# Swapping the stationary and the moving operand of a recurrent product in a four-layer chain

## The chip, the cores and the metric

The kernel runs on one core of a Trainium2 chip. The metric is device time in microseconds for one execution. Before the change it is 1146.39 us, the median of 3 runs (1146.38 to 1146.94).

## The reference, cut to what matters

Four layers are chained with residual additions over an input of batch 32, 128 time steps, 512 features:

```
x = x + L0(x, cond)      # a dense product, scaled per sample
x = x + L1(x, cond)      # a tanh recurrence
x = x + L2(x, cond)      # dense product plus a per-sample low-rank one
x = x + L3(x, cond)      # an LSTM
```

The change concerns L1, whose hidden state has 512 features:

```
xW = einsum('ntd,dh->nth', x, Wx) + b
next_h = tanh(prev_h @ Wh + xw)        # 128 times, one after the other
```

`prev_h` is [32, 512] and `Wh` is [512, 512]. L3 has the same shape of recurrence with gates of 4 x 512 columns, and is not touched.

## The kernel before, in words

Time is cut into 32 tiles of 4 steps (128 tokens, time by batch). Activations of L0 to L2 are held feature-major: 128 features of a chunk on the partitions, 4 chunks (`KC`), then time and batch. Each fp32 operand of a product is split into two fp16 parts, high and low, and a product is the sum of three: high by high, weight low by high, and weight high by low.

All engines run orders written out by hand. In tile i of the main loop (i from 2 to 30) TensorE runs, in a row: LSTM step t, RNN step r, `z` (the low-rank product's first half), `l0` of the next tile, half of `x3_base`, RNN step r+1, LSTM step t+1, `gates_x` twice, LSTM step t+2, RNN step r+2, the rest of `x3_base`, `x3_low_rank`, `l1`, RNN step r+3, LSTM step t+3, `gates_x` twice. LSTM steps lag the RNN steps by two tiles. So four RNN steps stand in each tile, two of them behind an LSTM step and ahead of dense products, two behind dense products and ahead of an LSTM step. RNN steps 0 to 7 stand in the preparation, where weights are loaded and split, steps 8 to 123 in the main loop, and steps 124 to 127 in a separate last tile.

There are two forms of product. In the dense form (`split_product`, line 1461) the weights are stationary, 128 columns of them are loaded for each matmul, and the activations move: 128 columns in `l0`, `l1` and `x3_base`, 64 in `z` and `x3_low_rank`. In the tiled form (`gates_products`, line 1525, and `rnn`, line 1573) the activations, 32 columns, are stationary, and the weights move. The array is used as four tiles of 32 columns: four matmuls with `tile_position` (0, 32j), j from 0 to 3, each write another 32 partitions of the bank. An RNN step in this form is 48 matmuls: 3 products, 4 chunks of 128 features, 4 tiles, each with 128 moving columns. Its result has the batch on the partitions in four blocks of 32, with the hidden features permuted so that one transpose of 32x32 blocks on VectorE brings it to feature-major form.

What follows an RNN step's product on VectorE and ScalarE: the transpose out of PSUM (line 922), scaling and adding the input share `xw1T` (line 924), tanh (line 640), the high part `rnn_h16` (line 517), and on VectorE the low part (line 930). The product of the next RNN step begins when the high part is there (`rnn_hi_ready`) and waits once more, ahead of its last 16 matmuls, for the low part (`rnn_lo_ready`).

## Time and profile before

| | us |
|---|---|
| median of 3 runs | 1146.39 |
| the profiled execution | 1146.94 |
| its span, first to last instruction | 1145.1 |
| TensorE busy, of the span | 1105.8 (97%) |
| VectorE busy | 901.8 (79%) |
| ScalarE busy | 425.4 (37%) |

Busy time counts a stretch once however many matmuls lie in it, so of overlapping matmuls the page's mean duration of one (219 ns and more) is not what one costs: the distance between starts is. The chain of waits is what tells that cost: it names, for each piece of time, the instructions that nothing but TensorE's own order held. PE rows are matmuls, PEld rows the loads of stationary operands, DVE is VectorE, ACT is ScalarE.

### The profile page before, as it was taken

To read this page: it belongs to the slowest core of one execution; us is meant where nothing else is said; L and a number is where in the kernel's file an instruction comes from. 1 tells how busy PE (TensorE), PEld (TensorE's weight loads), DVE (VectorE), ACT (ScalarE), POOL (GpSimd) and SP (SyncE) were. 2 spreads that over 40 slices of the span, in tenths; PEclk is the share of its full clock that TensorE was granted. 3 is DMA by queue.
4 is the path that set the end of the run, shared out by engine and by line. 5 is a ranking of instruction groups with operands and counts; after the bars stand their busy time and mean duration, and the time that the engine had idled before them with its cause. 6 is when DMAs were issued, how large, how long until landed. Compare 5 with 4: busy or idle time off the path is not lost.

```text
span 1145.1 us, 56238 instructions
## 1 busy us (share of the span) xinstructions
PE 1105.8 (97%) x25596; PEld 752.3 (66%) x25596; DVE 901.8 (79%) x2660; ACT 425.4 (37%) x1036; POOL 54.9 (5%) x75
## 2 busy tenths in 40 slices
PE   5779999999999999999999999999999999999997
PEld 3446666766776676667667666766776676677597
DVE  6897888878878788787778878778878877777665
ACT  6793333333333333333333333333333333333332
POOL 1000000000000000000000000000000000000000
PEclk9989999999999999999999999999999999999999
DMA  9991000000000000000000000000000000000000
GB/s 337 404 364 39 21 21 4 21 21 22 21 22 21 4 21 21 22 22 21 21 12 12 21 22 21 22 21 19 6 21 22 21 21 21 13 3 12 12 14 22
DMA packets 24606, 51.34 MB, mean 45 GB/s; under 512 B 4160, under 2 KB 4288, under 8 KB 23344
## 3 DMA queue, kind: packets, MB, share of 16 engines
q1 hardware_dynamic: 23936, 47.49, 11.7%
q8 instruction: 200, 3.28, 1.2%
q14 instruction: 38, 0.31, 0.1%
q10 hardware_dynamic: 432, 0.26, 0.1%
HBM read 39.36 MB, written 8.39 MB: 42 GB/s over the span
## 4 chain that ended last, share of the span: by engine, by line
PE 91%; DMA 3%; DVE 3%; SPq 1%; ACT 1%; issue 1%; ACTq 0%; DVEq 0%
PE ps_gates L1525 55%; PE ps_l L1461 14%; PE ps_x L1461 7%; PE ps_rnn L1573 7%; DMA ring<-in_hw 3%; PE ps_z L1461 2%; PE ps_lr L1461 2%; PE ps_l L1525 2%; SPq L398 1%; PE ps_gates L1431 1%; DMA rows<-in_ln_b 1%; SPq L429 0%; DVE gates_ring L1096 0%; ACT rows L517 0%; SPq L418 0%
## 5 line engine op out<-in xcount | busy, mean ns | idle before, releaser
L1525 PE MATMUL ps_gates<-big,lstm_h 128*32 128x512 f16 (+1 forms) x6144 | 344.1, 372 | 1.8 <-DVE lstm_h L1129 1.7
L1525 PE MATMUL ps_gates<-big,rows 128*32 128x512 f16 (+1 forms) x6144 | 343.8, 372 | 0.7 <-ACT rows L517 0.6
L1525 PEld LDWEIGHTS ps_gates<-big,rows 128*32 128x32 f16 x6144 | 167.5, 97 | 159.3 <-issue 2.6
L1525 PEld LDWEIGHTS ps_gates<-big,lstm_h 128*32 128x32 f16 x6144 | 160.9, 97 | 146.7 <-DVE lstm_h L1129 2.5
L653 ACT ACTIVATE gates_ring<-gates_ring 128x256 f32<-128x256 f32 x128 | 53.4, 417 | 303.8 <-DVE gates_ring L1096 303.8
L1096 DVE SCALAR_TENSOR_TENSOR gates_ring<-ps_gates,tile_un,rows 128x256 f32<-128x256 f32 x248 | 108.7, 478 | 49.3 <-PE ps_gates L1525 49.2
L1573 PE MATMUL ps_rnn<-wh_hi,rnn_h 128*32 128x128 f16 x4096 | 103.3, 221 | 1.6 <-ACT rnn_h L517 0.7
L1126 DVE SCALAR_TENSOR_TENSOR late<-gates_ring,tile_g,cell_tanh 128x128 f16<-128x128 f32 x127 | 44.6, 352 | 60.2 <-ACT cell_tanh L662 60.2
L1573 PEld LDWEIGHTS ps_rnn<-wh_hi,rnn_h 128*32 128x32 f16 x4096 | 71.9, 97 | 26.5 <-issue 3.8
L1461 PE MATMUL ps_l<-xs,w_hi 128*128 128x128 f16 x1024 | 79.1, 221 | 1.4 <-DVE xs L833 1.4
L1461 PE MATMUL ps_l<-x,wx_hi 128*128 128x128 f16 x1024 | 78.1, 219 | 1.6 <-DVE x L833 1.6
L1461 PE MATMUL ps_x<-x,base_hi 128*128 128x128 f16 x1024 | 78.8, 220 | 0.0
L640 ACT ACTIVATE x_ring<-rnn_pre 128x128 f32<-128x128 f32 x128 | 39.4, 308 | 71.8 <-DVE rnn_pre L924 66.1
L1461 PEld LDWEIGHTS ps_x<-x,base_hi 128*128 128x128 f16 x1024 | 61.5, 98 | 5.0 <-issue 1.8
L924 DVE SCALAR_TENSOR_TENSOR rnn_pre<-rnn_turned,un_rnn,xw1T 128x128 f32<-128x128 f32 x128 | 61.1, 477 | 4.6
L1461 PEld LDWEIGHTS ps_l<-x,wx_hi 128*128 128x128 f16 x1024 | 61.7, 98 | 3.7 <-issue 3.6
L1461 PEld LDWEIGHTS ps_l<-xs,w_hi 128*128 128x128 f16 x1024 | 62.8, 99 | 1.8 <-DVE xs L833 1.7
L517 ACT ACTIVATE rnn_h<-x_ring,scales 128x128 f16<-128x128 f32 x128 | 51.4, 402 | 4.2
L662 ACT ACTIVATE cell_tanh<-cell 128x128 f32<-128x128 f32 x128 | 39.6, 310 | 33.6 <-DVE cell L1116 33.6
L517 ACT ACTIVATE x<-x_ring,tile_s 128x512 f16<-128x512 f32 x32 | 23.1, 722 | 77.7 <-DVE x_ring L935 77.7
L1573 PE MATMUL ps_rnn<-wh_lo,rnn_h 128*32 128x128 f16 x2048 | 51.3, 220 | 0.0
L517 ACT ACTIVATE x<-x1T,tile_s 128x512 f16<-128x512 f32 x32 | 23.1, 721 | 72.6 <-DVE x1T L902 72.6
(199 smaller groups left out, 1614.2 us busy)
## 6 DMA issues: line engine op xcount, KB each, us to landing
ring<-in_hw SPq DMA_DIRECT2D x16, 1024.0 KB, 15.0
xT_sb<-in_xT SPq DMA_DIRECT2D x32, 256.0 KB, 2.8
outT<-late SPq DMA_DIRECT2D x32, 256.0 KB, 2.0
big<-in_wx SPq DMA_DIRECT2D x5, 1024.0 KB, 14.7
big<-in_wh SPq DMA_DIRECT2D x5, 1024.0 KB, 14.3
big<-in_w SPq DMA_DIRECT2D x1, 1024.0 KB, 5.9
big<-in_hw SPq DMA_DIRECT2D x1, 1024.0 KB, 13.6
late<-in_base SPq DMA_DIRECT2D x1, 1024.0 KB, 14.3
```

The source lines that it names most:

```text
L398: sp.dma_start(ring[:, n % RING].rearrange("p (j n) -> p j n", j=RH), hw2[q // 2, RH * (q % 2):RH * (q % 2 + 1), P * k:P * k + P].rearrang ...
L517: return nc.scalar.activation(out_, in_, ACT.Copy, scale=scale)
L640: nc.scalar.activation(x2T[i % X2_RING][:, :, s], rnn_pre[:], ACT.Tanh).then_inc(rnn_h_ready, 1)
L653: nc.scalar.activation(gates[:, 0:2 * P], gates[:, 0:2 * P], ACT.Sigmoid).then_inc(gates_acted, 1)
L662: nc.scalar.activation(cell_tanh[:], cell[:], ACT.Tanh).then_inc(cell_tanh_ready, 1)
L924: nc.vector.scalar_tensor_tensor(rnn_pre[:], rnn_turned[:], un_rnn[:], xw1T[:, :, s], ALU.mult, ALU.add).then_inc(rnn_pre_ready, 1)
L1096: nc.vector.scalar_tensor_tensor(gates[:, columns], psum[:, columns], tile_un[:, a, 0:1], b3_sb[:, columns], ALU.mult, ALU.add).then_inc(g ...
L1126: nc.vector.scalar_tensor_tensor(lstm_hs, gates[:, 2 * P:3 * P], tile_g[:, following, 1:2], cell_tanh[:], ALU.mult, ALU.mult).then_inc(lst ...
L1431: last = nc.tensor.matmul(psum[B * j:B * j + B, columns], hyperT[:, k], ring[:, n % RING, D * j + columns.start:D * j + columns.stop], sta ...
L1461: last = nc.tensor.matmul(psum, w, x, start=(n == 0), stop=(n == len(triples) - 1))
L1525: last = nc.tensor.matmul(by_chunk_of_gate(bank[B * j:B * j + B, columns]), of_step, tile_columns(w, j)[:, gates], start=start, stop=stop, ...
L1573: last = nc.tensor.matmul(by_chunk(ps_rnn[B * j:B * j + B, 0:P]), rnn_h16[:, part, k], hidden_columns(w[:, k], j), start=(n == 0 and k == ...
```

## The change

The RNN step's product takes the dense form. The weights, 128 columns at a time, are stationary; the hidden state moves. High and low part of the state now lie side by side per chunk (`rnn_h16` is [P, KC, 2, B]), so that one matmul with the high weights sends both, 64 columns, and a second one with the low weights sends the high part alone, 32 columns. Per step there are 4 output chunks, each with 4 matmuls of 64 and 4 of 32 columns: 32 matmuls in place of 48. The result comes out feature-major, in two halves side by side, which have to be added. VectorE's transpose goes, and a second scaled addition out of PSUM comes (`rnn_half`). TensorE waits for the low part ahead of the whole step. VectorE's wait of `xw1` for the last `rnn_pre` goes too; its place is held by the order of VectorE and the wait on `rnn_half_ready`.

```diff
-        rnn_h16 = sb("rnn_h16", [P, 2, KC, B], fp16)
+        rnn_h16 = sb("rnn_h16", [P, KC, 2, B], fp16)
...
             def xw1(c):
                 dve.wait_ge(xw1_ps, c + 1)
-                wait(dve, rnn_pre_ready, STEPS * c)
...
-                nc.vector.transpose(rnn_turned[:], by_chunk(ps_rnn[:, 0:P])).then_inc(rnn_turned_ready, 1)
-                dve.wait_ge(rnn_turned_ready, r + 1)
-                nc.vector.scalar_tensor_tensor(rnn_pre[:], rnn_turned[:], un_rnn[:], xw1T[:, :, s],
+                sums = ps_rnn[:, 0:2 * P].rearrange("p (k h b) -> p k h b", h=2, b=B)
+                nc.vector.scalar_tensor_tensor(rnn_half[:], sums[:, :, 1], un_rnn[:], xw1T[:, :, s],
+                                               ALU.mult, ALU.add).then_inc(rnn_half_ready, 1)
+                dve.wait_ge(rnn_half_ready, r + 1)
+                nc.vector.scalar_tensor_tensor(rnn_pre[:], sums[:, :, 0], un_rnn[:], rnn_half[:],
                                                ALU.mult, ALU.add).then_inc(rnn_pre_ready, 1)
...
             def rnn(r):
-                wait(pe, rnn_hi_ready, r)
-                for n, (part, w) in enumerate(((0, wh1_hi), (0, wh1_lo), (1, wh1_hi))):
-                    if part == 1:
-                        wait(pe, rnn_lo_ready, r)
+                wait(pe, rnn_lo_ready, r)
+                for oc in range(KC):
+                    at = 2 * B * oc
                     for k in range(KC):
-                        for j in range(KC):
-                            last = nc.tensor.matmul(by_chunk(ps_rnn[B * j:B * j + B, 0:P]), rnn_h16[:, part, k],
-                                                    hidden_columns(w[:, k], j), start=(n == 0 and k == 0),
-                                                    stop=(n == 2 and k == KC - 1), tile_position=(0, B * j))
+                        nc.tensor.matmul(ps_rnn[:, at:at + 2 * B], wh1_hi[:, k, P * oc:P * oc + P],
+                                         rnn_h16[:, k].rearrange("p h b -> p (h b)"), start=(k == 0), stop=False)
+                    for k in range(KC):
+                        last = nc.tensor.matmul(ps_rnn[:, at:at + B], wh1_lo[:, k, P * oc:P * oc + P], rnn_h16[:, k, 0],
+                                                start=False, stop=(k == KC - 1))
                 last.then_inc(rnn_ps, 1)
```

On TensorE, in the main loop, the RNN step r behind an LSTM step and ahead of `z` (`ps_rnn` is the RNN's bank, `wh_hi` and `wh_lo` the parts of `Wh`, `rnn_h` the state; of a matmul the shape is stationary columns or partitions by moving columns) reads before:

```order
L1573 MATMUL ps_rnn<-wh_hi,rnn_h 32x128 [waits rnn_hi_ready]
L1573 MATMUL ps_rnn<-wh_hi,rnn_h 32x128 x15
L1573 MATMUL ps_rnn<-wh_lo,rnn_h 32x128 x16
L1573 MATMUL ps_rnn<-wh_hi,rnn_h 32x128 [waits rnn_lo_ready]
L1573 MATMUL ps_rnn<-wh_hi,rnn_h 32x128 x15
L1461 MATMUL ps_z<-x_16,a_hi 128x64 [waits zm_ready,x2_lo_ready]
```

In the same place on TensorE it reads after the change:

```order
L1569 MATMUL ps_rnn<-rnn_h,wh_hi 128x64 [waits rnn_lo_ready]
L1569 MATMUL ps_rnn<-rnn_h,wh_hi 128x64 x3
L1572 MATMUL ps_rnn<-rnn_h,wh_lo 128x32 x4
L1569 MATMUL ps_rnn<-rnn_h,wh_hi 128x64 x4
L1572 MATMUL ps_rnn<-rnn_h,wh_lo 128x32 x4
L1569 MATMUL ps_rnn<-rnn_h,wh_hi 128x64 x4
L1572 MATMUL ps_rnn<-rnn_h,wh_lo 128x32 x4
L1569 MATMUL ps_rnn<-rnn_h,wh_hi 128x64 x4
L1572 MATMUL ps_rnn<-rnn_h,wh_lo 128x32 x4
L1459 MATMUL ps_z<-x_16,a_hi 128x64 [waits zm_ready,x2_lo_ready]
```

Nothing else moved on TensorE; the step's 48 tiled matmuls became 32 untiled ones, and its two waits one.

On VectorE, what follows RNN step r+3 (`xw1T` is the input share, `ps_l` the bank of `l1`) reads before:

```order
L922 STREAM_TRANSPOSE rnn_turned<-ps_rnn 128x128 [waits rnn_ps]
L924 SCALAR_TENSOR_TENSOR rnn_pre<-rnn_turned,un_rnn,xw1T 128x128 [waits rnn_turned_ready]
L912 SCALAR_TENSOR_TENSOR xw1T<-ps_l,tile_s,b1T_sb 128x512 [waits rnn_pre_ready,xw1_ps]
L930 SCALAR_TENSOR_TENSOR rnn_h<-x_ring,scales,rnn_h 128x128 [waits rnn_hi_ready]
L1096 SCALAR_TENSOR_TENSOR gates_ring<-ps_gates,tile_un,rows 128x256 [waits gates_ps,tile_un_ready]
```

and on VectorE after the change:

```order
L919 SCALAR_TENSOR_TENSOR rnn_half<-ps_rnn,un_rnn,xw1T 128x128 [waits rnn_ps]
L922 SCALAR_TENSOR_TENSOR rnn_pre<-ps_rnn,un_rnn,rnn_half 128x128 [waits rnn_half_ready]
L908 SCALAR_TENSOR_TENSOR xw1T<-ps_l,tile_s,b1T_sb 128x512 [waits xw1_ps]
L928 SCALAR_TENSOR_TENSOR rnn_h<-x_ring,scales,rnn_h 128x4x32 [waits rnn_hi_ready]
L1094 SCALAR_TENSOR_TENSOR gates_ring<-ps_gates,tile_un,rows 128x256 [waits gates_ps,tile_un_ready]
```

The places in VectorE's order are the same; the transpose became a scaled addition that reads PSUM, and the addition behind it now reads PSUM as well.

## Rows read from the trace of the kernel before

**Rows 1.** The page's head: the span, then busy time, share, instructions of each engine.

```profile
span 1145.1 us, 56238 instructions
PE 1105.8 (97%) x25596; PEld 752.3 (66%) x25596; DVE 901.8 (79%) x2660; ACT 425.4 (37%) x1036; POOL 54.9 (5%) x75
```

**Rows 2.** Busy time of each engine by stretch, granted clock, DMA share; main loop.

```profile
core 0: us, PE busy (x) PEld busy (x) DVE busy (x) ACT busy (x) POOL busy (x), PEclk, DMA share, GB/s
110.00:500.00 390.00, 389.86 (x8968) 261.02 (x8960) 312.78 (x932) 132.82 (x351) 20.70 (x24) 1.00 0.06 18
500.00:900.00 400.00, 400.00 (x9232) 269.30 (x9228) 319.67 (x949) 137.20 (x361) 20.44 (x24) 1.00 0.06 19
900.00:1065.00 165.00, 165.00 (x3821) 111.40 (x3816) 129.53 (x386) 56.60 (x150) 7.09 (x8) 1.00 0.05 16
```

**Rows 3.** The chain of waits, one tile: start, length, engine, bank, line, instructions.

```profile
603.07 0.67 PE ps_rnn L1573 x48
603.74 0.81 PE ps_z L1461 x24
604.55 2.68 PE ps_l L1461 x48
607.23 1.34 PE ps_x L1461 x24
608.57 0.79 PE ps_rnn L1573 x48
609.35 10.36 PE ps_gates L1525 x192
619.71 0.67 PE ps_rnn L1573 x48
620.38 1.45 PE ps_x L1461 x24
621.83 0.70 PE ps_lr L1461 x24
622.53 2.68 PE ps_l L1461 x48
```

**Rows 4.** The instructions of line 1573, 100 to 1065 us: duration min/median/max ns.

```profile
L1573 PE MATMUL ps_rnn<-wh_hi,rnn_h x3712: 219/219/230, 102.9 to 1058.4; 128*32 128x128 f16 x196
L1573 PE MATMUL ps_rnn<-wh_lo,rnn_h x1856: 219/219/219, 103.1 to 1058.2; 128*32 128x128 f16 x186
```

**Rows 5.** The instructions on the bank `ps_lr` in dense form, with their shapes.

```profile
L1461 PEld LDWEIGHTS ps_lr<-zm,b_hi x512: 97/98/98, 92.3 to 1113.4; 128*128 128x128 f16 x171
L1461 PE MATMUL ps_lr<-zm,b_hi x512: 192/193/193, 92.4 to 1113.4; 128*128 128x64 f16 x171
```

**Rows 6.** The chain of waits, 20 to 23 us: eight untiled fp32 matmuls, 32 columns.

```profile
20.36 1.91 PE ps_l L1409 x8
```

**Rows 7.** The chain of waits, last tiles: `z` behind tiled matmuls of 256 columns.

```profile
1103.94 0.89 PE ps_z L1461 x24
```

**Rows 8.** VectorE's instructions of three lines: duration min/median/max ns, starts, shapes.

```profile
L922 DVE STREAM_TRANSPOSE rnn_turned<-ps_rnn x128: 304/308/317, 40.9 to 1093.9; 128x128 f32<-128x128 f32 x128
L924 DVE SCALAR_TENSOR_TENSOR rnn_pre<-rnn_turned,un_rnn,xw1T x128: 350/352/1520, 41.3 to 1094.3; 128x128 f32<-128x128 f32 x128
L1096 DVE SCALAR_TENSOR_TENSOR gates_ring<-ps_l,tile_un,rows x16: 340/343/351, 1095.9 to 1140.1; 128x128 f32<-128x128 f32 x16
```

**Rows 9.** Timeline of one tile: the low part (L930) and the RNN step behind it.

```profile
603.99 0.31 DVE L922 STREAM_TRANSPOSE rnn_turned<-ps_rnn 128x128 f32<-128x128 f32 x1
607.02 0.31 DVE L930 SCALAR_TENSOR_TENSOR rnn_h<-x_ring,scales,rnn_h 128x128 f16<-128x128 f32 x1
608.50 0.41 PE L1573 MATMUL ps_rnn<-wh_hi,rnn_h 128*32 128x128 f16 x16
623.66 0.31 DVE L930 SCALAR_TENSOR_TENSOR rnn_h<-x_ring,scales,rnn_h 128x128 f16<-128x128 f32 x1
625.14 0.41 PE L1573 MATMUL ps_rnn<-wh_hi,rnn_h 128*32 128x128 f16 x16
```

**Rows 10.** The chain of waits in the preparation, RNN steps 5 and 6.

```profile
68.58 1.07 PE ps_rnn L1573 x48
...
71.57 0.27 DVE rnn_h L930
71.84 0.04 issue
71.89 0.41 PE ps_rnn L1573 x16
72.29 0.91 PE ps_gates L1431 x8
...
73.22 9.99 DMA ring<-in_hw
```

**Rows 11.** The last tile: timeline around RNN step 125.

```profile
1072.21 2.77 PE L1525 MATMUL ps_gates<-big,lstm_h 128*32 128x512 f16 x48 [0.41 <-DVE lstm_h L1129]
1074.69 0.35 DVE L930 SCALAR_TENSOR_TENSOR rnn_h<-x_ring,scales,rnn_h 128x128 f16<-128x128 f32 x1 [0.81 <-ACT rnn_h L517]
1074.81 0.40 PE L1573 MATMUL ps_rnn<-wh_hi,rnn_h 128*32 128x128 f16 x16
```

More of the change, by code:

```diff
@@ L159, in build @@
         x3_lr = rows[:, 3]
-        rnn_turned = sb("rnn_turned", [P, KC, B])
+        rnn_half = sb("rnn_half", [P, KC, B])
         rnn_pre = sb("rnn_pre", [P, KC, B])
         newton = sb("newton", [P, KC, B])
-        rnn_h16 = sb("rnn_h16", [P, 2, KC, B], fp16)
+        rnn_h16 = sb("rnn_h16", [P, KC, 2, B], fp16)
         cell = sb("cell", [P, P])
@@ L172, in build @@
         ysq, aeT, hyperT = (x[:].rearrange("p (k b) -> p k b", b=B) for x in (added, cell_tanh, lstm_h))
-        var_d, root_d, newton_d = rnn_turned[:], rnn_pre[:], newton[:]
+        var_d, root_d, newton_d = rnn_half[:], rnn_pre[:], newton[:]
         ps_l0 = bank("ps_l0")
@@ L274, in build @@
         rnn_ps = sem("rnn_ps")
-        rnn_turned_ready = sem("rnn_turned_ready")
+        rnn_half_ready = sem("rnn_half_ready")
         rnn_pre_ready = sem("rnn_pre_ready")
@@ L306, in tile_columns @@
             return w.rearrange("p (k g j q) -> p j g k q", k=KC, g=GATES, q=B)[:, j]
-        def hidden_columns(w, j):
-            return w.rearrange("p (k j q) -> p j k q", j=KC, q=B)[:, j]
         def by_gate(x):
@@ L643, in rnn_high @@
                 act.wait_ge(rnn_h_ready, r + 1)
-                high(rnn_h16[:, 0], x2T[r // STEPS % X2_RING][:, :, r % STEPS], s_h).then_inc(rnn_hi_ready, 1)
+                high(rnn_h16[:, :, 0], x2T[r // STEPS % X2_RING][:, :, r % STEPS], s_h).then_inc(rnn_hi_ready, 1)
             def rnn(r):
@@ L698, in _ @@
             act.wait_ge(h_scale_ready, 1)
-            high(rnn_h16[:, 0], condT_sb[:], s_h).then_inc(h0_hi, 1)
+            high(rnn_h16[:, :, 0], condT_sb[:], s_h).then_inc(h0_hi, 1)
             wx1_high(1)
@@ L929, in rnn_out @@
                 dve.wait_ge(rnn_hi_ready, r + 1)
-                nc.vector.scalar_tensor_tensor(rnn_h16[:, 1], x2T[i % X2_RING][:, :, s], s_h, rnn_h16[:, 0],
+                nc.vector.scalar_tensor_tensor(rnn_h16[:, :, 1], x2T[i % X2_RING][:, :, s], s_h, rnn_h16[:, :, 0],
                                                ALU.mult, ALU.subtract).then_inc(rnn_lo_ready, 1)
@@ L1209, in _ @@
             dve.wait_ge(h0_hi, 1)
-            low(rnn_h16[:, 1], condT_sb[:], s_h, rnn_h16[:, 0]).then_inc(h0_lo, 1)
+            low(rnn_h16[:, :, 1], condT_sb[:], s_h, rnn_h16[:, :, 0]).then_inc(h0_lo, 1)
             weight_scale(3, 4, wh1_scale_ready)
```

## The prediction, made before the changed kernel ran

> **What bounds the kernel now.** I read four views in this order. The page's head gives TensorE 97% of the span and VectorE 79% [rows 1]. The busy time by stretch shows where TensorE's missing 3% are: not in the main loop. From 110 to 1065 us TensorE is busy in 954.9 of 955 us, at a granted clock of 1.00, which is the 2.4 GHz level, while VectorE is busy in 762.0 us, 80% [rows 2]. The chain of waits over one tile (33.3 us) then has nothing in it but TensorE's own groups, back to back [rows 3]. So in 29 of the 32 tiles each nanosecond added to TensorE's row of matmuls is a nanosecond of the kernel, and each nanosecond on another engine costs nothing as long as it stays inside its slack. The last view is the timeline, for that slack.
>
> What an RNN step costs TensorE: 48 matmuls in 0.67 us, or in 0.79 us where dense products stand ahead of it [rows 3]. The median duration of one, 219 ns [rows 4], is no price: they overlap. 0.67 us over 12 groups of four tiles is 56 ns for a group. The dense form with 128 moving columns costs the same per single matmul: 2.68 us over 48 is 56 ns. With 64 moving columns 24 matmuls take 0.70 us, 29 ns each [rows 3, 5].
>
> **TensorE's part of the change.** Counted in moving columns the two forms are equal: 12 groups of 128 are 1536 columns, and 16 matmuls of 64 plus 16 of 32 are 1536. What differs is that 12 groups become 32 matmuls one after the other, each with its own load of 128 columns of weights. The 16 of 64 columns have a row: 16 x 29.2 ns = 0.467 us. For the 16 of 32 columns in fp16, untiled, the trace has no row, and I bound them.
> - From below: 128 columns cost 56 ns and 64 cost 29.2, so 64 columns are worth 26.8 and 2.4 ns are fixed. Were that all, 32 columns would cost 13.4 + 2.4 = 15.8 ns. The step is then 0.467 + 0.253 = 0.720 us, 0.05 us more than now.
> - From above: a matmul of 32 columns has the same load as one of 64 and less to send, so 29.2 ns. The step is then 0.934 us, 0.26 us more. The only untiled rows with 32 columns are fp32, at 1.91 / 8 = 0.24 us each [rows 6]; they are no bound here, since an fp16 load of 128 columns is seen to fit in 29 ns [rows 3, 5].
>
> I take 26 ns, nearer to the upper end: the 64-column row is the nearest one, and of the two things in a pair, the load and the sending, only the second gets shorter. The step is then 0.467 + 16 x 0.026 = 0.883 us, and the change of one step is 0.883 - 0.672 = +0.21 us.
>
> The trace shows a fixed part of 2.4 ns per matmul between 128 and 64 columns and cannot show a floor under it. The Trainium skill has one: "TensorE: Matmul & The Clock Gate", section "Back-to-back issue gap", gives about 60 cycles (25 ns) for 1 to 64 columns. The 29 ns seen at 64 columns stand above that floor, and no row here tests it at 32. By it a step would be an estimated 0.467 + 0.400 = 0.867 us and the whole sum about 2 us less than mine.
>
> **Switching between the forms.** Dense behind tiled costs extra: 24 matmuls of `z` take 0.81 us behind an RNN step where the 24 of `ps_lr` take 0.70, and 24 of `ps_x` take 1.45 against 1.34, so 0.11 us. Tiled behind dense too: 0.79 against 0.67, 0.12 us [rows 3]. In the main loop their number stays at four in a tile. Each RNN step stands between an LSTM step (tiled) and a dense product; the switch that was on one side of it is now on the other. What can change is the size, as it is now LSTM matmuls of 512 columns that are drained. The nearest row is `z` behind matmuls of 256 columns, 0.89 us against 0.81 [rows 7]. That bounds it at 0 to +0.08 us for two switches in a tile, 0 to +4.6 us in all. I take 0, since what the chain counts there may be the last tiled matmuls' own time. It stays in the range.
>
> **VectorE's part.** Out goes a transpose of 308 ns, in comes a scaled addition of 128x128 out of PSUM, for which the LSTM's sums give 343 ns; the second addition, 352 ns, moves from SBUF to PSUM input and may fall to 343 or stay [rows 8]. That is +0.03 us for a step, at most +0.05. The dropped wait in `xw1` is worth 0 to 0.05 us in a tile. Both lie beside TensorE's work. The cover is this: the low part of a step is ready 1.17 us before the next RNN step starts (607.02 + 0.31 = 607.33 against 608.50; 623.97 against 625.14) [rows 9]. This is also the cover of the new, earlier wait: the whole step now stands behind `rnn_lo_ready`, and behind it in TensorE's queue stand LSTM step t+1 and both `gates_x`. At the other two steps of a tile 10 us lie between. TensorE's longer step delivers its sum 0.2 us later, but the next RNN step comes later too. The transposed sum is read at 603.99, 0.3 us after the last matmul's start; there VectorE will stand still for 0.1 to 0.3 us, and it has 20% to spare. Were the cover gone, the price would be the excess itself, twice a tile.
>
> **Preparation and last tile.** Steps 0 to 7 lie between weight loads, and only steps 5 and 6 are in the chain [rows 10]. Step 5: +0.21 +0.04 us, and 0.1 for a switch that is new there (both neighbours are tiled). Step 6: now only its last 16 matmuls follow the low part, 0.41 us; afterwards all of it does: 0.41 - 0.22 + 0.88 = 1.07, so +0.66 us, and 0.1 for a switch. Together +1.1 us, passed on through the transfer of 9.99 us that a later unit waits for. The other steps there lie under that waiting. Last tile: step 124 is followed by a wait of 0.41 us for the LSTM's state [rows 11], which takes up its +0.21. Step 125 starts at 1074.81, while the low part ends at 1075.04: +0.23 for the wait, +0.21, and two new switches, 0.2, in all +0.65. Steps 126 and 127 run beside VectorE's chain; I add 0.1.
>
> **The sum.** Steps 8 to 123 are 116 (3712 / 32 by [rows 4]): 116 x 0.21 = +24.4 us. With +1.1 and +0.7 that is +26.2 us. Against the profiled execution, 1146.9 us (span 1145.1 and 1.8 around it), it makes 1173.1 us; that execution was 0.5 us above the median, so 1172.5 us for the median.
>
> **The rivals.**
> - *Streaming alone.* The 32-column matmul costs 15.8 ns. For: the straight line through 128 and 64 columns. Against: only two points, and neither is short enough for a load to show. 116 x 0.05 + 1.5 = +7 us: 1154 us.
> - *The load sets the pair.* It costs 29 ns whatever it sends. For: same load, same form as the 64-column row. Against: 26.8 of the 29.2 ns there are explained by columns. 116 x 0.262 + 1.9 = +32 us: 1179 us, and up to 1183 with the larger switches.
> - *The early wait binds.* If VectorE's chain from the sum to the low part grows by more than the 1.17 us of cover, TensorE stands still twice a tile. For: two additions now read PSUM, and line 924 has a maximum of 1520 ns [rows 8]. Against: that maximum is in the trace already and TensorE is never idle in the loop [rows 2]; the added length is 0.05 us. At an excess of 0.3 us: 58 x 0.3 = +17 on top, 1190 us.
> - *Not slower.* TensorE's untiled matmuls of 32 columns run at 12.8 ns or less in `rnn`: 0.467 + 16 x 0.0128 = 0.672 us, the present price, and the whole change is then paid by nothing, 1146 to 1148 us. It decides at that 12.8 ns. For: tiled matmuls come at 0.67 / 48 = 14 ns each, loads included, so instructions can be fed at about that rate [rows 3]. Against: those are four side by side on four parts of the array; 13.4 ns is already what 32 columns cost to send.
>
> **How the numbers follow.** Forecast, 20 to 28 ns for the short matmul: 66%. The load sets the pair: 15%. Streaming alone: 11%. Early wait, or any other stall of the same size: 4%. Not slower: 4%, of which half within 0.2%. The range for 8 in 10 runs from 1160 us (19 ns) to 1182 us (29 ns and part of the larger switches); it leaves out the low end of streaming alone, the stall and not slower. 0.2% (2.3 us), about what a measurement of this kernel can tell from no change, is left far behind by every case but the last: slower 0.96, same 0.03, faster 0.01.
>
> **What would show it.** In the changed kernel's chain of waits `ps_rnn` should have 32 matmuls in 0.88 us behind an LSTM step's switch (about 1.0 with it), `z` behind it 0.70 in place of 0.81, and four switches in a tile. Inside a step, four short matmuls should take 0.10 us and four long ones 0.117. A tile should last 33.3 + 0.85 = 34.1 us. TensorE should still be busy without a gap from 110 us on, and VectorE's share should fall to 79% with more time spent waiting for `ps_rnn`. If TensorE shows waits for the low part inside the loop, or four short matmuls take 0.065 us or 0.117 us, the corresponding step above is wrong.

## The result, and the profile after

The changed kernel takes 1167.36 us, the median of 4 runs (1166.99 to 1167.61), against 1146.39 us (1144.63 to 1146.94, 4 runs). The ratio is 1.0185, with a 95% interval of 1.0173 to 1.0198. The forecast was 1172.5 us, from 1160 to 1182: slower, as forecast, by 21 us in place of 26.

The page's head of the changed kernel (span, then busy time, share and instructions of each engine) answers to [rows 1]:

```profile
span 1166.8 us, 52111 instructions
PE 1130.2 (97%) x23548; PEld 773.9 (66%) x23548; DVE 899.6 (77%) x2660; ACT 424.4 (36%) x1036; POOL 53.7 (5%) x75
```

There are 2048 matmuls fewer (128 steps, 16 fewer in each), and TensorE is busy 24 us longer. The main loop by stretch (busy time of each engine, granted clock, DMA share) answers to [rows 2]:

```profile
110.00:1065.00 955.00, 955.00 (x19752) 648.10 (x19744) 744.38 (x2218) 319.20 (x843) 47.06 (x56) 1.00 0.06 18
```

TensorE is still busy for the whole loop at a granted clock of 1.00, the 2.4 GHz level. VectorE falls to 78% of the loop. So the time is in TensorE's own row, and the chain of waits of one tile (start, length, bank, line, matmuls) shows where. It is the counterpart of [rows 3]:

```profile
612.78 0.22 PE ps_rnn L1569 x4
613.01 0.09 PE ps_rnn L1572 x4
...
613.75 0.71 PE ps_z L1459 x24
614.46 2.68 PE ps_l L1459 x48
617.14 1.34 PE ps_x L1459 x24
618.48 0.12 PE ps_rnn L1569 x4
...
619.34 10.47 PE ps_gates L1523 x192
629.81 0.22 PE ps_rnn L1569 x4
...
630.77 1.35 PE ps_x L1459 x24
632.12 0.70 PE ps_lr L1459 x24
```

Against [rows 3] it reads so. The step behind an LSTM step takes 0.97 us (612.78 to 613.75) where it took 0.67, and `z` behind it falls from 0.81 to 0.71. The step behind dense products takes 0.86 (618.48 to 619.34) for 0.79, and the LSTM matmuls behind it rise from 10.36 to 10.47. The first four matmuls at 0.22 in place of 0.12 us are the switch, now ahead of the step; `ps_l`, `ps_x` and `ps_lr` stand as before.

Two pairs of such sums give (0.30 - 0.10 + 0.07 + 0.11) x 2 = 0.76 us for a tile. Over 20 tiles, from the start of one RNN step r to the next, a tile lasts 33.28 us before and 34.05 after: +0.767 us. From the start of step 8 to that of step 124, the 29 tiles of the main loop, it is 965.9 us before and 987.8 after, +21.9 us: the first of these tiles grows by only 0.4.

The timeline of TensorE in the same step gives the distance of starts, which is the cost of one:

```profile
612.72 0.29 PE L1569 MATMUL ps_rnn<-rnn_h,wh_hi 128*128 128x64 f16 x4
612.84 0.26 PE L1572 MATMUL ps_rnn<-rnn_h,wh_lo 128*128 128x32 f16 x4
612.95 0.28 PE L1569 MATMUL ps_rnn<-rnn_h,wh_hi 128*128 128x64 f16 x4
613.06 0.26 PE L1572 MATMUL ps_rnn<-rnn_h,wh_lo 128*128 128x32 f16 x4
613.16 0.28 PE L1569 MATMUL ps_rnn<-rnn_h,wh_hi 128*128 128x64 f16 x4
```

Four long ones fill 0.11 to 0.12 us, four short ones 0.10 to 0.11. From the unrounded starts over 20 tiles, and with each matmul priced by the distance to the next one's start, a short one costs 25.9 ns on average (28 or 29 for the first of four, 25.0 for the other three) and a long one 28.8. The 31 distances inside a step add up to 850 ns, 27.4 each.

### The profile page after: what moved, and what is told of

It reads as the page before. It is cut to its first block, busy times and chain, and to the rows that moved or that the text cites. A ratio compares the mean times of both kernels' runs of the same rounds, so it can differ in the third digit from the quotient of the medians.

```text
span 1166.8 us, 52111 instructions
## 1 busy us (share of the span) xinstructions
PE 1130.2 (97%) x23548; PEld 773.9 (66%) x23548; DVE 899.6 (77%) x2660; ACT 424.4 (36%) x1036; POOL 53.7 (5%) x75
## 4 chain that ended last, share of the span: by engine, by line
PE 92%; DMA 3%; DVE 2%; SPq 1%; ACT 1%; issue 1%; ACTq 0%; DVEq 0%
PE ps_gates L1523 55%; PE ps_l L1459 14%; PE ps_x L1459 7%; PE ps_rnn L1569 6%; PE ps_rnn L1572 4%; DMA ring<-in_hw 2%; PE ps_lr L1459 2%; PE ps_z L1459 2%; PE ps_l L1523 2%; SPq L395 1%; PE ps_gates L1429 1%; DMA rows<-in_ln_b 1%; SPq L426 0%; DVE gates_ring L1094 0%; SPq L415 0%
## 5 line engine op out<-in xcount | busy, mean ns | idle before, releaser
L1523 PEld LDWEIGHTS ps_gates<-big,lstm_h 128*32 128x32 f16 x6144 | 158.2, 97 | 148.1 <-DVE lstm_h L1127 2.0
L1569 PE MATMUL ps_rnn<-rnn_h,wh_hi 128*128 128x64 f16 x2048 | 120.5, 192 | 2.0 <-DVE rnn_h L928 1.9
L1572 PE MATMUL ps_rnn<-rnn_h,wh_lo 128*128 128x32 f16 x2048 | 116.3, 177 | 0.0
L1569 PEld LDWEIGHTS ps_rnn<-rnn_h,wh_hi 128*128 128x128 f16 x2048 | 93.0, 96 | 34.7 <-issue 27.4
L1572 PEld LDWEIGHTS ps_rnn<-rnn_h,wh_lo 128*128 128x128 f16 x2048 | 91.1, 97 | 0.0
L1459 PE MATMUL ps_l<-xs,w_lo 128*128 128x128 f16 x512 | 50.0, 220 | 0.0
```

The costliest lines, as they stand in the source:

```text
L1459: last = nc.tensor.matmul(psum, w, x, start=(n == 0), stop=(n == len(triples) - 1))
L1523: last = nc.tensor.matmul(by_chunk_of_gate(bank[B * j:B * j + B, columns]), of_step, tile_columns(w, j)[:, gates], start=start, stop=stop, ...
L1569: nc.tensor.matmul(ps_rnn[:, at:at + 2 * B], wh1_hi[:, k, P * oc:P * oc + P], rnn_h16[:, k].rearrange("p h b -> p (h b)"), start=(k == 0), ...
L1572: last = nc.tensor.matmul(ps_rnn[:, at:at + B], wh1_lo[:, k, P * oc:P * oc + P], rnn_h16[:, k, 0], start=False, stop=(k == KC - 1))
```

## The experiments

"Tile" below is always that distance, averaged over 20 tiles. Ratios are to the kernel before.

**The two kernels once more.** The first pair of profiles disagreed with itself: the changed kernel reached its first `gates_x` at 93.74 us, 1.4 us earlier than the kernel before at 95.16. No line was changed in either copy.

> The kernel before, looked at once more. The two profiles compared so far differ in the preparation: the kernel before had TensorE at a granted clock of 0.50 from 83 to 86 us, and began its first LSTM input product at 95.16 us; the changed one kept 1.00 there and began at 93.74 us. Theory A (that fall is a matter of one execution's phase, not of the kernel): in this second look the start lies anywhere between 93.2 and 95.3 us, and if the clock stays at 1.00 from 83 to 86 us it lies 1.4 us earlier, near 93.7. Theory B (the fall belongs to the kernel before, as its TensorE stands idle longer ahead of that stretch): the clock is 0.50 again and the start is at 95.2 within 0.2. The main loop is the same to 0.1 us for both: 33.28 us for a tile.

> The changed kernel, looked at once more. Theory A: the start of the first LSTM input product may come out up to 1.5 us later than 93.74 us, with a clock below 1.00 in some stretch between 70 and 90 us. Theory B: 93.7 within 0.2, clock 1.00 from 83 to 86 us. The main loop is the same: 34.04 us for a tile, 0.76 us more than before.

Measured: 1144.74 us (span 1143.0) and 1167.66 us (span 1165.9). The windows of the preparation in the first profile of the kernel before (busy time of each engine, then the granted clock, DMA share, GB/s):

```profile
80.00:83.00 3.00, 1.07 (x16) 0.41 (x16) 3.00 (x5) 2.19 (x2) 0.00 (x0) 0.98 1.05 384
83.00:84.00 1.00, 0.74 (x8) 0.40 (x12) 1.00 (x2) 0.55 (x1) 0.00 (x0) 0.50 0.63 229
84.00:85.00 1.00, 1.00 (x12) 0.20 (x4) 0.90 (x2) 1.00 (x2) 0.00 (x0) 0.50 0.35 135
85.00:86.00 1.00, 1.00 (x13) 0.88 (x10) 1.00 (x1) 0.64 (x1) 0.00 (x0) 0.50 0.02 6
```

and the same of its second execution:

```profile
80.00:83.00 3.00, 1.61 (x28) 0.47 (x20) 3.00 (x5) 2.79 (x3) 0.00 (x0) 1.00 1.05 383
83.00:84.00 1.00, 0.77 (x16) 0.42 (x16) 1.00 (x2) 0.03 (x1) 0.00 (x0) 1.00 0.58 217
84.00:85.00 1.00, 1.00 (x22) 0.77 (x15) 1.00 (x2) 0.91 (x1) 0.00 (x0) 1.00 0.35 129
```

In the first execution the granted clock was 0.50 (1.2 GHz) for three microseconds, after TensorE had been busy in 1.07 of 3 us; in the second it had been busy in 1.61 of 3 and stayed at 1.00. In the first one's chain of waits `x3_base` stands at 1.99 us, against 1.45 in [rows 3]:

```profile
85.19 1.99 PE ps_x L1461 x24
```

The changed kernel kept 1.00 in this stretch both times. With the clock nearly alike in the two second executions (0.61 and 0.56 from 66 to 73 us, 1.00 from there to 86) the first `gates_x` starts at 93.83 us before and 93.91 after: the change costs the preparation 0.1 us. Of these two spans the difference is 22.9 us.

Where the forecast put its +1.1 us is the transfer behind RNN step 6. It is in the chain of waits of the kernel before's second execution:

```profile
73.86 9.32 DMA ring<-in_hw
```

and of the changed kernel's second:

```profile
74.39 8.88 DMA ring<-in_hw
```

The issue is 0.53 us later, the landing 0.09 us (83.18 and 83.27). In the profiles of [rows 10] it took 9.99 us from 73.22 and landed at 83.21. The transfer waits for bandwidth: from 66 to 83 us the DMA share is 1.05 at 383 to 387 GB/s in these executions. Ten of the profiled executions of this document have this transfer in their chain. It is issued between 73.02 and 74.50 us and lands between 82.67 and 83.27, and the one issued last (in the 16-column kernel of the next experiment) lands at 82.95.

**The short matmul's price: 64 columns and 16.** Two edits of one line of `rnn`. In the first the low weights send both halves, 64 columns (their product with the low part is added, which the reference's split leaves out). In the second they send 16 of 32 samples, so half of that product is missing.

```diff
-  ps_rnn[:, at:at + B],      ..., rnn_h16[:, k, 0]
+  ps_rnn[:, at:at + 2 * B],  ..., rnn_h16[:, k].rearrange("p h b -> p (h b)")    # low_sends_64
+  ps_rnn[:, at:at + B // 2], ..., rnn_h16[:, k, 0, 0:B // 2]                     # low_sends_16
```

> The changed kernel, with the 16 matmuls of the low weights sending both halves of the state, 64 columns in place of 32. Theory A (a short matmul has a floor of about 25 ns, and 64 columns cost 29): a step grows by 16 x (29.2 - 26.0) = 0.05 us, 118 steps give +6 us, so 1173 us, 1.005 of the changed kernel, 1.0235 of the kernel before. Theory B (streaming alone prices a matmul, 13.4 ns for 32 columns more): 16 x 0.0134 = 0.21 us a step, +25 us, 1192 us. Theory C (the load of 128 columns of weights prices it and columns do not matter at 32 or 64): no change, 1167 us.

> The changed kernel, with the 16 matmuls of the low weights sending only the first 16 samples, 16 columns in place of 32; the low weights' share of the other 16 samples is left out. Theory A (a floor of about 25 ns under a matmul with its load): the short ones stay at 25 ns, a step loses at most 16 x 1 ns, so 1165 to 1167 us. Theory B (streaming prices it): 16 x 6.7 ns = 0.11 us less a step, -12.6 us, 1155 us.

Measured: 1175.68 us with 64 columns (1175.45 to 1176.12; ratio to before 1.0267, interval 1.0250 to 1.0284) and 1166.60 us with 16 (1.0188, interval 1.0172 to 1.0203). Tiles 34.333 and 34.033 us against 34.047. The timeline with 16 columns:

```profile
612.39 0.29 PE L1569 MATMUL ps_rnn<-rnn_h,wh_hi 128*128 128x64 f16 x4
612.51 0.25 PE L1572 MATMUL ps_rnn<-rnn_h,wh_lo 128*128 128x16 f16 x4
612.62 0.28 PE L1569 MATMUL ps_rnn<-rnn_h,wh_hi 128*128 128x64 f16 x4
```

and with 64:

```profile
616.83 0.29 PE L1569 MATMUL ps_rnn<-rnn_h,wh_hi 128*128 128x64 f16 x4
616.95 0.28 PE L1572 MATMUL ps_rnn<-rnn_h,wh_lo 128*128 128x64 f16 x4
617.07 0.28 PE L1569 MATMUL ps_rnn<-rnn_h,wh_hi 128*128 128x64 f16 x4
```

Halving the columns leaves the distances where they were: the 31 of a step add up to 850 ns with 16 columns as with 32. Doubling them brings nearly all to 29.2, and the 31 to 909 ns. So there is a floor of about 25 ns under a matmul that brings its own 128 columns of weights, and 32 columns lie on it, 64 above it. Whether the load of the weights or something else of such a pair sets this floor, no run shows. The 64-column form cost 8.3 us more, by the medians, where 6 was expected. By the starts 0.059 us in 116 steps are 6.8 us, and the matmul behind the step comes later (123 ns in place of 106 ahead of LSTM matmuls, 29 in place of 25 ahead of dense ones), 1.3 us. That is 8.1 of the 8.3.

**The order inside a step.** The two weights alternate chunk by chunk.

```diff
                     for k in range(KC):
                         nc.tensor.matmul(... wh1_hi ...)
-                    for k in range(KC):
                         last = nc.tensor.matmul(... wh1_lo ...)
```

> The changed kernel, with each matmul of the low weights right behind the one of the high weights of the same chunk, in place of four and four. In the changed kernel the starts of short matmuls lie 28, 28, 25 and 25 ns apart behind four long ones. Theory A (each matmul has its own price, 29.2 ns for 64 columns and 25 ns for 32): a step takes 16 x 54.2 = 0.867 us, 0.01 us less than now, -1 us in all, 1166 us. Theory B (the load of the next weights, started late behind long matmuls, sets the price): each short one behind a long one costs 28 ns, a step takes 0.92 us, +4 us, 1171 us.

Measured: 1168.13 us (1.0200, interval 1.0185 to 1.0215), tile 34.067. A long and a short one together take 55.1 ns alternating and 54.8 in fours. The order is worth 0.02 us in a tile, and neither theory had its size.

**A switch by itself.** In the kernel before, RNN step r is moved behind `z`: the work is the same, with two changes of form more in a tile.

```diff
                 lstm(t)
-                rnn(r)
                 z(a1)
+                rnn(r)
```

> The kernel before, with RNN step r of each tile put behind z in place of ahead of it: the same 48 tiled matmuls, the same 24 of z, but two switches between the forms more in each of the 29 tiles of the main loop. Theory A (a switch from tiled to dense matmuls or back costs about 0.1 us of TensorE by itself): z follows LSTM matmuls (+0.10), the RNN step follows z (+0.09 to 0.12) and l0 follows the RNN step as z did; a tile takes 33.28 + 0.20 = 33.48 us, +5.7 us in all, 1.005 of the kernel before. Theory B (what the chain counts at a switch is only the tail of matmuls that would have been there anyway): a tile stays at 33.28 us and the time at 1.000.

Measured: 1152.36 us (1.0065, interval 1.0050 to 1.0080), tile 33.539, which is +0.259 us. The chain of waits of this kernel:

```profile
606.92 0.81 PE ps_z L1461 x24
607.72 0.78 PE ps_rnn L1573 x48
608.51 2.79 PE ps_l L1461 x48
```

`z` keeps its extra (now behind the LSTM), the RNN step has 0.11 for following a dense product, and `ps_l` has 0.11 for following tiled ones. By the distances of starts, 0.22 of the 0.259 us belong to the two changes of form: 106 ns over the usual distance into dense, 94 into tiled, and 10 ns more inside the group behind each. The other 0.04 are no price of a change: in 5 of 20 tiles the first matmul of `gates_x(t+3)` starts 0.01 to 0.24 us late. A change of form thus costs 0.10 to 0.12 us of TensorE's time, in either direction, with 128 columns or 512 ahead of it.

**The earlier wait by itself.** The kernel before, with the wait for the low part ahead of the whole step.

```diff
-                wait(pe, rnn_hi_ready, r)
+                wait(pe, rnn_lo_ready, r)
...
-                    if part == 1:
-                        wait(pe, rnn_lo_ready, r)
```

> The kernel before, with the whole RNN step behind the wait for the low part, as the change has it, and the product as it was. Theory A (the low part is there 1.2 us ahead of every step of the main loop): a tile stays at 33.28 us, and only steps outside the loop pay, 0 to 0.7 us in all, 1.000 within its interval. Theory B (the early wait is part of the change's +22 us): a tile grows by up to 0.2 us and the time by 1 to 6 us.

Measured: 1144.99 us (0.9998, interval 0.9988 to 1.0007), tile 33.28. The wait costs nothing, with the old product and the cover that it leaves.

**Is there cover on VectorE?** To the changed kernel an addition of 128x512 into a spare tile is added, between the two scaled additions of each RNN step; nothing reads it.

```diff
+                nc.vector.tensor_tensor(spare[:], wh1_lo[:, 0], wh1_lo[:, 0], ALU.add)
                 dve.wait_ge(rnn_half_ready, r + 1)
```

> The changed kernel, with an addition of 128x512 into a spare tile, some 0.7 us of VectorE, between the two additions of each RNN step; its result is not used. Theory A (TensorE bounds the loop, and VectorE's chain has 1.15 us of cover twice a tile): a tile stays at 34.05 us though VectorE's busy time grows by about 88 us; only the last tile, where VectorE's chain decides, grows, by 1 to 3 us, so 1.001 to 1.003 of the changed kernel. Theory B (VectorE's longer chain is in the measured +0.77 us of a tile): a tile grows by 0.3 us or more, +9 us or more.

Measured: 1176.76 us (1.0272, interval 1.0255 to 1.0289), 9 us above the changed kernel. Of these, 2.4 us are there when the first `gates_x` starts (96.34 us), 0.3 come behind step 124, and 6.5 in between: the tile is 34.19 us, uneven, and what it has gained stands between the matmuls of `gates_x`. What TensorE waited for in the loop (engine, bank and line, releaser: us in total, times, longest):

```profile
PE ps_gates L1525 <- DVE gates_ring L1096: 1.7, 6, 0.6
PE ps_rnn L1571 <- DVE rnn_h L930: 0.4, 1, 0.4
```

The cover of the low part held, in all steps but one. What broke was another cover, which the forecast had not named: `gates_x` of step t+3 needs the PSUM bank that VectorE's sums of LSTM step t+1 empty. On VectorE's timeline:

```profile
592.81 1.65 DVE L922 TENSOR_TENSOR spare<-wh_lo 128x512 f32<-128x512 f16 x1
594.38 0.34 DVE L924 SCALAR_TENSOR_TENSOR rnn_pre<-ps_rnn,un_rnn,rnn_half 128x128 f32<-128x128 f32 x1
...
595.80 0.87 DVE L1096 SCALAR_TENSOR_TENSOR gates_ring<-ps_gates,tile_un,rows 128x256 f32<-128x256 f32 x2
```

The added instruction takes 1.65 us because GpSimd multiplies from 592.64 to 593.91 (last section). In the changed kernel the sums of that step end at 623.04 (622.16 + 0.88), and `gates_x` of t+3 is due about 1.4 us later. Neither theory is upheld whole.

**Fewer switches.** If a switch costs about 0.11 us, it should pay to have fewer. The kernel before with one dense block in a tile has two changes of form in place of four. TensorE's order is LSTM t, RNN r, then `z`, `l0`, `x3_base`, `x3_low_rank` and `l1` in a row, then RNN r+1, and the rest of the recurrent work, with the `gates_x` units (12 in each, 0.22 us a unit) dealt out between the LSTM steps. The orders of VectorE and ScalarE follow it. (Conditions for the first and last tiles are left out below.)

```diff
                 z(a1)
                 l0(c)
-                x3_base(a1, (0, 1))
+                x3_base(a1, (0, 1)); x3_base(a1, (2, 3)); x3_low_rank(a1); l1(c)
                 rnn(r + 1)
                 lstm(t + 1)
-                gates_x(t + 2); gates_x(t + 3)
+                gates_x(t + 2); gates_x_part(t + 3, 0, 4)
+                rnn(r + 2)
                 lstm(t + 2)
-                rnn(r + 2)
-                x3_base(a1, (2, 3)); x3_low_rank(a1); l1(c)
+                gates_x_part(t + 3, 4, 12); gates_x_part(t + 4, 0, 8)
                 rnn(r + 3)
                 lstm(t + 3)
-                gates_x(t + 4); gates_x(t + 5)
+                gates_x_part(t + 4, 8, 12); gates_x(t + 5)
```

> The kernel before (RNN product in tiled form), with the dense products of a tile in one block (z, l0, all of x3_base, x3_low_rank, l1) behind RNN step r, in place of two blocks: two switches in each of the 29 tiles in place of four. The LSTM input products are spread in three stretches of 16 units (3.46 us each) between the LSTM steps t+1, t+2, t+3 and t+4, and VectorE's and ScalarE's orders follow. Nothing is left out. Theory A (a switch costs TensorE 0.10 to 0.13 us by itself): a tile takes 33.28 - 0.20 to 0.26 = 33.02 to 33.08 us, -6 to -7.5 us in all, 1138 to 1139 us, 0.994 of the kernel before. Theory B (the stretches of 3.5 to 4.1 us between LSTM steps are too short for VectorE's chain of 3.1 us with the RNN's work and the scales beside it): TensorE waits for the LSTM's state, by 0.3 us or more twice a tile, and the time comes out at 1.000 to 1.02.

Measured: 1293.79 us (1.1269, interval 1.1243 to 1.1295). TensorE's longest wait in the loop:

```profile
PE ps_l L1458 <- DVE x L832: 76.2, 25, 3.5
```

`l1` reads what `l0` of the same tile gives. In the kernel before 15.3 us lay between the end of the one and the start of the other, here 3.4. The mean granted clock fell to 0.947. Neither theory had expected so much.

The second version puts VectorE's `x1` ahead in its order, takes the maximum of x later, and deals the units 14, 15 and 19 (the diff shows the first of the three places):

```diff
-                gates_x_part(t + 3, 0, 4)
+                gates_x_part(t + 3, 0, 2)
...
                 lstm_cell(t)
...
+                x1(c)
                 lstm_turned(t)
+                x1_low(c)
                 lstm_out(t)
```

> The kernel of the last run (dense products of a tile in one block, two switches a tile), with VectorE's order mended. In that run TensorE waited up to 3.5 us in each tile for the low part of x1, as VectorE first finished the LSTM's step t; and its clock fell. Now VectorE does x1 of the next tile ahead of the transposes of step t, the maximum of x is taken later, and the LSTM input products are spread over the three stretches as 14, 15 and 19 units, so that each stretch with what lies in it is 3.7 to 4.1 us. Theory A (a switch costs TensorE 0.10 to 0.13 us by itself, and the loss of the last run was VectorE's order): TensorE is busy without a gap again at a clock of 1.00, a tile takes 33.02 to 33.08 us, 1138 to 1139 us, 0.994 of the kernel before. Theory B (one block leaves VectorE's chain from l0 over x1 to l1, 3.4 us, too little time in any order): TensorE still waits ahead of l1, 0.3 us or more a tile, 1.003 or more.

Measured: 1173.65 us (1.0242, interval 1.0228 to 1.0256), tile 34.25. The wait for `x1` is gone; two waits stand in its place:

```profile
PE ps_gates L1519 <- DVE gates_ring L1095: 11.4, 28, 0.5
PE ps_gates L1519 <- DVE lstm_h L1128: 6.9, 28, 0.6
```

The third moves the small instructions on scales from LSTM step t+2's chain into the dense block:

```diff
+                gate_scales(i)                     # behind x3_first
                 rnn_sums(r + 1)
+                tile_scales(i + 2, 1, 0)
                 rnn_out(r + 1)
+                tile_undo(i + 2, 1, 0)
...
                 rnn_sums(r + 2)
-                tile_scales(i + 2, 1, 0); tile_undo(i + 2, 1, 0)
                 rnn_out(r + 2)
-                gate_scales(i)
```

> The kernel of the last run, with VectorE's ten small instructions on scales moved. There l1 no longer waited, but TensorE waited 0.5 us for the sums of step t+2 and 0.2 us for the LSTM's state behind them, as ten scale instructions stood ahead of those sums on VectorE, one of them held up to 1.34 us beside a GpSimd multiplication; a tile took 34.25 us. Now these instructions stand beside the dense block and around RNN step r+1, where VectorE waited 0.5 to 0.85 us four times in a tile. Theory A (two switches less save 0.20 to 0.26 us a tile once nothing else waits): a tile takes 33.02 to 33.08 us, TensorE has no idle time from 150 to 1050 us, and the time is 1138 to 1139 us, 0.994 of the kernel before. Theory B (VectorE, with 26.6 us of work and 4 us of waits for ScalarE in a tile, has no order that keeps up with one dense block): TensorE still waits 0.2 us or more a tile, and the time is 1.000 or more.

Measured: 1156.60 us (1.0093, interval 1.0076 to 1.0110), tile 33.67. One wait in the loop comes back in most tiles:

```profile
PE ps_gates L1520 <- DVE lstm_h L1128: 9.4, 21, 0.7
```

The cause stands on VectorE's timeline, the chain of LSTM step t+1:

```profile
621.06 0.88 DVE L1095 SCALAR_TENSOR_TENSOR gates_ring<-ps_gates,tile_un,rows 128x256 f32<-128x256 f32 x2 [0.55 <-PE ps_gates L1520]
...
623.40 1.31 DVE L1125 SCALAR_TENSOR_TENSOR late<-gates_ring,tile_g,cell_tanh 128x128 f16<-128x128 f32 x1 [0.47 <-ACT cell_tanh L662]
```

Line 1125 takes 1.31 us where it takes 0.35 in other steps, because GpSimd multiplies from 623.29 to 624.56.

The fourth deals the units 17, 14 and 17, so that TensorE has 0.65 us more to do before it needs that state:

```diff
-                gates_x_part(t + 3, 0, 2)
+                gates_x_part(t + 3, 0, 5)
...
-                gates_x_part(t + 3, 2, 12); gates_x_part(t + 4, 0, 5)
+                gates_x_part(t + 3, 5, 12); gates_x_part(t + 4, 0, 7)
...
-                gates_x_part(t + 4, 5, 12)
+                gates_x_part(t + 4, 7, 12)
```

> As dense_together_3 (the kernel before with one dense block in each tile, so two changes of form in a tile instead of six), with gates_x units of TensorE dealt anew between the LSTM's steps: 17, 14 and 17 units of 0.22 us instead of 14, 15 and 19. Between lstm(t+1) and lstm(t+2) TensorE then has 0.65 us more of other work. Theory A (what held dense_together_3 up was the one late LSTM state: VectorE's L1125 takes 1.31 us instead of 0.35 where it starts while GpSimd multiplies xsT, 0.96 us more, and TensorE loses 0.74 us of it in most tiles; with 0.65 us of cover the wait all but goes): tile 33.0 to 33.2 us instead of 33.67, near 1140 us in all (1137 to 1144), under the 1145 of the kernel before. Theory B (the time lies in the rest of the new order: PSUM buffers that the next gates_x wait for, or the shorter third stretch, so that the wait only moves to gates_x(t+5), whose buffer is free 0.1 us before it is wanted): the tile stays at 33.5 to 33.7, 1152 to 1157 us.

Measured: 1151.59 us (1149.93 to 1151.99; 1.0044, interval 1.0030 to 1.0058), tile 33.53. The tile is in theory B's range (33.5 to 33.7), the time 0.4 us below it, and far from theory A. The wait for `lstm_h` is gone from the list of TensorE's matmuls (that of its loads still has 1.8 us of it, in 9 tiles), but three distances between starts are longer than the rest: 0.35 in place of 0.21 us at the first matmul of `gates_x(t+5)` (599.81), 0.22 in place of 0.03 where `l1` begins (612.74), and behind RNN step r+2 0.14 on average in place of 0.05 (0.25 at 623.34). The first is the buffer of theory B. VectorE's sums, in this kernel's timeline, end at 599.76, and TensorE goes on 0.05 us later:

```profile
598.88 0.88 DVE L1095 SCALAR_TENSOR_TENSOR gates_ring<-ps_gates,tile_un,rows 128x256 f32<-128x256 f32 x2 [0.35 <-PE ps_gates L1520]
```

Averaged over 20 tiles, and with 10 ns more just behind each, these come to 0.16 + 0.20 + 0.10 = 0.46 us in a tile. Without them the tile would be 33.06 us, against 33.28 before. So two switches less are worth 0.22 us in a tile, what two more had cost, and 6 us in all. That is an estimate, which no run reached. (The "six" changes of form in the last expectation are a slip: the traces have four in a tile before and two here.) None of the four beats the kernel before.

## Why the prediction came out as it did, point by point

- **What bounds the kernel: right.** TensorE's row has no gap in the loop, before or after, and the added time is in it: 21.9 of the 22.9 us between the two spans at equal clock are in the 29 tiles.
- **The short matmul, 26 ns: right.** It costs 25.9. Against streaming alone (15.8) and the load that sets the pair (29) stand the 16-column run, where nothing got shorter, and the 64-column run, where 3 ns a matmul and 8 us came on top. The reason given was half of it: that only the sending gets shorter does not say where this ends, and the 16-column run shows that it ends at 25. The Trainium skill, "TensorE: Matmul & The Clock Gate", section "Back-to-back issue gap", has a floor of about 25 ns for 1 to 64 columns, stated for a single matmul without its load. The trace, with a load ahead of each matmul, agrees at 16 and 32 columns; at 64 it has 29.2 ns, and the measurement decides. By the page's floor the forecast would have been about 2 us lower, and nearer.
- **The step, +0.21 us: with its switches it was +0.19, the term of the sum that was mis-sized most.** 116 steps should have brought 24.4 us, and brought 21.9. Tiles differ by 0.767 us, not by 0.844. Of the 0.08 us that are missing, 0.03 are in the new step (31 distances of 27.4 ns and one of 25.0 are 0.875, not 0.883), 0.01 in the old one (0.675, not 0.672), and 0.02 in the switches (next point). The last 0.01 us is what is left of `z` and `x3_base` behind the step (27 ns less) and the LSTM's matmuls (20 ns more). That makes 2.2 of the missing 2.5 us; the rest is the first tile of the loop, which grew by 0.4 us less than the others. Counted without switches, the step grew by 0.20.
- **Switches, number equal and size +0: right, with a small gain.** Tiled to dense costs 106 ns over the usual distance in both kernels (152 less 46 before, 312 less 206 after), so that 512 columns drain no slower than 128. The +4.6 us held open for that did not come. What [rows 7] shows is not the switch alone: the 0.08 us on top are one distance of 113 ns in place of 29 inside `z`, at 1104.43 us. Dense to tiled costs 93 ns behind 128 columns (149 less 56) and 81 behind 32 (106 less 25), 0.02 us a tile.
- **VectorE and the early wait: right, though one cover was missing.** The wait costs nothing (`before_waits_low`). In the changed kernel the low part ends at 617.18 and the next step begins at 618.32, 1.14 us of cover for 1.17 in [rows 9]. But the low part isn't the only thing behind VectorE's longer work: with the added instruction it was the sums for `gates_x` that came late.
- **Preparation, +1.1 us: wrong.** It was +0.1. The step that failed is that the delay is passed on through the transfer. The delay itself was nearly as forecast: from the landing ahead of step 5 (67.01 and 66.65 us) to the issue it is 6.85 us before and 7.74 after, 0.89 more. On the clock the issue got later by 0.53 us, and the landing by 0.09, for it was set by bandwidth. [rows 10] shows this transfer at 9.99 us from its issue, and I read the issue as the cause because the chain stands on it. The two ends are different things: a length from issue to landing includes the queue ahead of it, and shrinks when the issue comes later.
- **Last tile, +0.7: right.** From the start of step 124 to the end are 75.5 us before and 76.3 after in the second executions (76.3 and 77.5 in the first ones): +0.8 and +1.1.
- **The base, which no step of the prediction questioned.** The sum was set on an execution that had lost 1.3 us to the half clock in the preparation (first `gates_x` at 95.16 against 93.83), and on a median of 1146.39 us, where the kernel's second execution took 1144.74. Another 0.85 us of the first execution lie behind the start of step 124.

Summed, the parts measured are 0.1 up to the first `gates_x`, 0.1 from there to step 8, 21.9 in the 29 tiles and 0.8 behind them: 22.9 us, as the two spans differ, where the forecast had 26.2. Of the 5.1 us between forecast and result, 3.3 are thus in the sum (mainly 2.5 for the steps with their switches and 1.0 for the preparation), and the other 1.8 in the base.

## What to carry to other kernels

To swap the operands of a product is to change its number of instructions at an equal number of columns: price each form by the distance of starts, and look for a shape below which that distance stops falling (here about 25 ns at 32 columns or fewer, with 128 columns of weights for each). Before an order is rearranged to save changes of form, list for each PSUM bank and each state how long before its use it is ready; the gain of two switches, 0.22 us in a tile, was lost again to waits of 0.1 to 0.7 us. And a later issue delays a transfer only if the transfer isn't waiting for bandwidth: look at the DMA share up to the landing.

## What the runs showed of the hardware

**VectorE stands still while GpSimd multiplies, if both its inputs are in SBUF.** GpSimd's `xsT` (128x512 fp32, 1.27 us) runs once in a tile. In the profiles of five of these kernels, every two-input instruction of VectorE in the loop that works on 128 or 512 elements, begins during it and takes both from SBUF ended at one fixed time after GpSimd did: 0.14 to 0.16 us after for 128 elements, 0.54 to 0.56 for 512, whenever it had begun. So did some that begin up to 0.1 us ahead of it. Those that begin earlier kept their length, and where they overlapped it by more than 0.1 us, GpSimd ended 1.13 to 1.16 us after them. Those that take one input from PSUM run at their usual length. In the kernel before, `rnn_pre` (line 924) took its turned sum from SBUF, and on the timelines of VectorE and GpSimd one reads:

```profile
544.02 1.48 DVE L924 SCALAR_TENSOR_TENSOR rnn_pre<-rnn_turned,un_rnn,xw1T 128x128 f32<-128x128 f32 x1
544.07 1.28 POOL L479 TENSOR_TENSOR xsT<-xT_sb,ysT 128x512 f32<-128x512 f32 x1 [7.12 <-issue]
```

Here GpSimd began 0.05 us later, ended at 545.35, and line 924 ended at 545.50. The 1520 ns maximum of [rows 8] is a case of the same kind. After the change the same addition reads PSUM, in the middle of GpSimd's multiplication:

```profile
620.11 1.28 POOL L476 TENSOR_TENSOR xsT<-xT_sb,ysT 128x512 f32<-128x512 f32 x1 [6.90 <-issue]
620.46 0.35 DVE L922 SCALAR_TENSOR_TENSOR rnn_pre<-ps_rnn,un_rnn,rnn_half 128x128 f32<-128x128 f32 x1
620.95 0.99 DVE L830 SCALAR_TENSOR_TENSOR x<-x1T,tile_s,x 128x512 f16<-128x512 f32 x1
```

It keeps its 0.35 us, in all 17 cases of the loop; in the kernel before 17 were held, 14 that began during the multiplication and three just ahead of it. So the change took a stall of up to 1.2 us out of the RNN's own chain, which does not show in the time, since that chain is covered. The stall did not vanish. In both kernels VectorE is held once in each of the 28 multiplications of the loop; after the change it is `x`'s low part, line 830 above with 0.99 us where it usually takes 0.75, in 26 of them, where it was 8 before (line 833). The Trainium skill, "SBUF — State Buffer", section "SBUF: two separate sides", has the rule: an instruction of VectorE with two SBUF inputs and one of GpSimd that reads SBUF lock each other out for the whole instruction. The trace agrees, with the ends above. One can use it: the operand of a critical addition is better left in PSUM, or GpSimd's work moved to where VectorE's order has none that matters.

**A half clock by chance.** The same program showed the granted clock at 0.50 from 83 to 86 us in one execution and at 1.00 in the next, and its runs spread over 2.3 us (1144.63 to 1146.94), where the changed kernel's spread over 0.6. That the spread comes from this is likely and not shown. In the 54 executions of the kernel before that were timed beside the experiments, the 30 up to 1145.3 us have a mean granted clock of 0.9944, and the 20 from 1145.8 us on have 0.9932. Three microseconds at half clock would take 0.0013 off the mean of such a run, about that difference; where in those runs the clock fell, only a profile could tell.
